# Attention product with the exponentials as stationary weights, V and a column of ones streamed

### What does this kernel compute?

```python
scores = jnp.einsum('bhqd,bhkd->bhqk', q, k) * scale
scores = jnp.where(causal[None, None], scores, -jnp.inf)
m = jnp.max(scores, axis=-1, keepdims=True)
exp_scores = jnp.exp(scores - m)
denom = jnp.sum(exp_scores, axis=-1, keepdims=True)
C = jnp.exp(lobo_log).reshape(1, H, 1, 1)
attn = exp_scores / (denom + C)
y = jnp.einsum('bhqk,bhkd->bhqd', attn, v)
return y.transpose(0, 2, 1, 3).reshape(b, t, H * DH) @ Wo
```

### What was edited?

The product now has a 128 x 128 block of PT (keys x queries) as weights and streams 65 columns: V of one head and a column of ones that is stored beside it. So queries are on partitions, the row sum is the 65th column, and the separate sums are gone. At the end of a unit (one head, 512 queries) VectorE adds the constant to the sums, takes reciprocals and multiplies at eviction; the result is stored as bf16 (256 columns of a unit), and the FFN stage loads each tile with one transposing DMA. The copy of the transposed maxima moves from VectorE to ScalarE. PT shrinks from 44 to 12 blocks, since a product needs only one head's block, and the lag of the product from 48 to 31 steps.

```diff
+VW = DH + 2
-    V = sb("V", [128, NST * E], BF16, att)
+    V = sb("V", [128, NST * H * VW], BF16, att)
+    V3 = V[:].rearrange("p (n e) -> p n e", e=VW)
+                    vown.count(vector.memset(V3[:, :, DH:DH + 1], 1.0))
-    NPT = 44
-    LE, LX, LP, LT = 26, 18, 48, 6
+    NPT = 12
+    LE, LX, LP, LT = 26, 18, 31, 6
     NMAIN = 80 * NPAIR
-    NSTEP = NMAIN + LP + 42
+    NSTEP = NMAIN + LP + 3
...
-                    for hd in range(2):
-                        a = E * j + 64 * (2 * p + hd)
+                    for t in range(max(0, j - 4 * Q), 4):
                         mm = tensor.matmul(
-                            out=S[64 * hd:64 * hd + 64,
-                                  512 * 6 + off:512 * 7],
-                            lhsT=V[:, a:a + 64], rhs=pt(p, Q, hd, j, off),
-                            start=(j == 0), stop=(j == 4 * Q + 3))
-                    mm.then_inc(p_done, 1)
-
-                def sums(p, Q, jj):
...
+                            out=S[:, 512 * (6 + hd) + 65 * t:
+                                  512 * (6 + hd) + 65 * t + 65],
+                            lhsT=pt(p, Q, hd, j, 128 * t, 128 * t + 128),
+                            rhs=V3[:, H * j + 2 * p + hd, 0:65],
+                            start=(j == 0 and t == 0), stop=(j == 4 * Q + 3))
                     mm.then_inc(p_done, 1)
...
+                def normalize(n, p, Q, hd):
+
+                    U = 8 * (NPAIR * s + p) + 2 * Q + hd
+                    h = 2 * p + hd
+                    o3 = S[:, 512 * (6 + hd):512 * (6 + hd) + 260].rearrange(
+                        "q (i e) -> q i e", i=4)
+                    vector.wait_ge(p_done, n + 1)
+                    need(vector, o_sb, U - 1)
+                    vector.tensor_scalar(
+                        out=den[U % 2][:, 0:4].unsqueeze(2),
+                        in0=o3[:, :, 64:65],
+                        scalar1=c16[:, h:h + 1], scalar2=None,
+                        op0=ALU.add).then_inc(o_den, 1)
+                    vector.wait_ge(o_den, U + 1)
+                    vector.reciprocal(den[U % 2][:, 4:8],
+                                      den[U % 2][:, 0:4]).then_inc(o_rec, 1)
+                    vector.wait_ge(o_rec, U + 1)
+                    need(vector, o_out[U % 2], 16 * (U // 2))
+                    vector.tensor_tensor(
+                        oS[U % 2][:].rearrange("q (i e) -> q i e", i=4),
+                        o3[:, :, 0:64],
+                        den[U % 2][:, 4:8].unsqueeze(2).to_broadcast(
+                            [128, 4, 64]), ALU.mult).then_inc(o_sb, 1)
...
-                        vector.tensor_copy(
-                            out=QT[P % 2][hd][96:128, 512 * Q:512 * (Q + 1)],
-                            in_=S[96:128, 2048:2560]).then_inc(m_row, 1)
...
-                        vector.tensor_copy(out=uS[B % 2][:],
-                                           in_=bank(6)).then_inc(u_sb, 1)
...
+                        scalar.copy(
+                            out=QT[P % 2][hd][96:128, 512 * Q:512 * (Q + 1)],
+                            in_=S[96:128, 2048:2560]).then_inc(m_row, 1)
...
-                        scalar.copy(out=dS[B % 2][:],
-                                    in_=bank(7)).then_inc(d_sb, 1)
...
+                            out=a_scr[s, 4 * Q:4 * Q + 4, :,
+                                      a:a + 64].rearrange("i q e -> q i e"),
+                            in_=oS[U % 2][:].rearrange(
+                                "q (i e) -> q i e", i=4)).then_inc(
+                                    o_out[U % 2], 16)
...
-                need(sync, f_aT, t - 1)
-                sync.dma_start(
-                    out=uT[t % 2][:].rearrange("p (k t) -> p k t", k=8),
-                    in_=u_scr[s, i]).then_inc(f_u_in[t % 2], 16)
...
+                need(sync, f_o_ps, t - 1)
+                sync.dma_start_transpose(
+                    out=aT[t % 2][:].rearrange("p (k t) -> p k t", k=8),
+                    in_=a_scr[s, i]).then_inc(f_aT[t % 2], 16)
...
-                gpsimd.tensor_tensor(aT[t % 2][:], uT[t % 2][:],
-                                     rT[t % 2][:], ALU.mult).then_inc(f_aT, 1)
```

More of the change, by code:

```diff
@@ L73, in build_program @@
     din("wo", [E, E], F32)
-    din("lobo8", [128, 1], F32)
+    din("lobo16", [128, H], F32)
     din("wgT", [E, INNER], F32)
@@ L83, in build_program @@
     out_d = nc.dram_tensor("out", [SEQ, T, E], F32, kind="ExternalOutput").ap()
-    u_scr = dscr("u_scr", [SEQ, NST, 128, NPAIR, 128], F32)
-    den_scr = dscr("den_scr", [SEQ, 8, 4, NPAIR, 256], F32)
-    r_scr = dscr("r_scr", [SEQ, NST, 2, NPAIR, 128], F32)
+    a_scr = dscr("a_scr", [SEQ, NST, 128, E], BF16)
     w8_scr = dscr("w8_scr", [3, 128, 32768], FP8)
@@ L126, in build_program @@
     c_onesf = sb("sb_c_onesf", [128, 128], F32)
[L127 to L130, removed]
+    lb16 = sb("lb16", [128, H], F32)
+    c16 = sb("c16", [128, H], F32)
     accb = sb("accb", [128, 96], F32)
@@ L144, in _ @@
             for name, buf in (("c_ident", c_ident), ("c_mask", c_mask),
-                              ("c_onesf", c_onesf), ("lobo8", lb8)):
+                              ("c_onesf", c_onesf), ("lobo16", lb16)):
                 sync.dma_start(out=buf[:], in_=d[name]).then_inc(const_in, 16)
@@ L151, in _ @@
             scalar.wait_ge(const_in, 16 * 4)
-            scalar.activation(out=c8[:], in_=lb8[:],
+            scalar.activation(out=c16[:], in_=lb16[:],
                               func=AF.Exp).then_inc(lobo_exp, 1)
@@ L304, in stage_prologue @@
             wob = [sb("wob_%d" % b, [128, E], BF16, sc) for b in range(2)]
-        else:
-            dn = [sb("dn%d" % b, [128, 256], F32, sc) for b in range(2)]
         P0 = NPAIR * s
@@ L333, in _ @@
                 load_wq(sync, P0)
-                if s == 1:
-                    sums_load(sync, 0, dn)
                 for i in range(NST):
@@ L365, in _ @@
                         sync.wait_ge(a_wo_out[b], 16 * 4)
-                else:
-                    sums_store(sync, 0, dn)
             @blk.gpsimd
@@ L473, in _ @@
                 if s == 1:
-                    sums_invert(vector, 0, dn)
                     for wi in range(3):
@@ L507, in evict @@
                         scalar.wait_ge(a_v_ps, NST * s + i + 1)
-                        scalar.copy(out=V[:, E * i:E * (i + 1)],
-                                    in_=S[:, 2048:3072]).then_inc(a_v, 1)
+                        scalar.copy(
+                            out=V3[:, H * i:H * (i + 1), 0:DH],
+                            in_=S[:, 2048:3072].rearrange(
+                                "p (h e) -> p h e", e=DH)).then_inc(a_v, 1)
                 if s == 0:
@@ L609, in build_program @@
                 if n == 79 or m_items[n + 1][0:2] != m_items[n][0:2]}
[L612 to L628, removed]
+    e_end = {n: e_items[n][0:2] for n in range(80)
+             if n == 79 or e_items[n + 1][0:2] != e_items[n][0:2]}
     def stream(x, lag, count=NMAIN):
@@ L638, in build_program @@
     p_done = sem("p_done")
-    u_sb, u_out = sem("u_sb"), sems("u_out", 2)
-    d_sb, d_out = sem("d_sb"), sems("d_out", 2)
+    o_den, o_rec, o_sb, o_out = (sem("o_den"), sem("o_rec"), sem("o_sb"),
+                                 sems("o_out", 2))
     w_in, w_abs = sems("w_in", 4), sem("w_abs")
@@ L678, in stage_attention @@
                for b in range(2)]
-        uS = [sb("uS%d_%d" % (s, b), [128, 512], F32, sc) for b in range(2)]
-        dS = [sb("dS%d_%d" % (s, b), [128, 512], F32, sc) for b in range(2)]
+        oS = [sb("oS%d_%d" % (s, b), [128, 256], BF16, sc) for b in range(2)]
+        den = [sb("den%d_%d" % (s, b), [128, 8], F32, sc) for b in range(2)]
         wr = [sb("wr%d_%d" % (s, b), [128, 1024], F32, sc) for b in range(4)]
@@ L686, in bank, with pt @@
             return S[:, 512 * b + off:512 * b + w]
-        def pt(p, Q, hd, j, off=0):
+        def pt(p, Q, hd, j, off=0, end=512):
             n = (80 * p + e_pos[(Q, hd, j)]) % NPT
-            return PT[:, 512 * n + off:512 * (n + 1)]
+            return PT[:, 512 * n + off:512 * n + end]
         def projected(x, lag):
@@ L726, in _ @@
                     at = stream(x, LP + 2)
[L727 to L730, removed]
-                        sync.dma_start(
[L732 to L746, removed]
+                    if at and at[1] in e_end:
+                        P = NPAIR * s + at[0]
+                        Q, hd = e_end[at[1]]
+                        U = 8 * P + 2 * Q + hd
+                        a = 64 * (2 * at[0] + hd)
+                        sync.wait_ge(o_sb, U + 1)
+                        sync.dma_start(
+                            out=a_scr[s, 4 * Q:4 * Q + 4, :,
[3 more added lines that the diff above has]
+                                    o_out[U % 2], 16)
                     if s == 1 and x - 5 in piece_at:
@@ L754, in _ @@
                 for b in range(2):
-                    sync.wait_ge(u_out[b], 16 * 2 * NPAIR * (s + 1))
```

(127 more changed lines are left out.)

### What did one profiled run look like?

How to read it: one execution, slowest core, us unless ns; L and a number is a source line. 1 busy time by engine, 2 the same in 40 slices (tenths; PEclk the granted TensorE clock), 3 DMA queues, 4 the chain that set the end, 5 groups by cost and what they waited for, 6 DMA issues and landing times. The chain is left out here.

```text
span 3157.0 us, 52373 instructions; the slowest of 8 cores (3147.6 to 3157.0 us)
## 1 busy us (share of the span) xinstructions
PE 2864.3 (91%) x15010; PEld 1181.8 (37%) x15010; DVE 1939.8 (61%) x3111; ACT 1223.7 (39%) x2062; POOL 650.8 (21%) x1060
## 2 busy tenths in 40 slices
PE   2789999999478999999938999999999999999997
PEld 0233333333123333333313444444444444444443
DVE  5377777777337777777715556556555655655552
ACT  1257777777225777777722111111111111111110
POOL 1333333331024555554300000000000000000000
PEclk9889999999788999999969999999999999999998
DMA  8443333323624444443562233233323323332321
GB/s 228 126 121 108 108 105 99 105 92 95 164 60 128 127 128 123 126 125 115 155 202 63 62 85 78 58 87 76 78 64 84 77 59 86 77 76 65 84 57 47
DMA packets 335312, 315.76 MB, mean 100 GB/s; under 512 B 213056, under 2 KB 286400, under 8 KB 334016
## 3 DMA queue, kind: packets, MB, share of 16 engines
q1 hardware_dynamic: 335040, 312.41, 36.8%
HBM read 212.99 MB, written 49.02 MB: 83 GB/s over the span
## 5 line engine op out<-in xcount | busy, mean ns | idle before, releaser
L903 DVE TENSOR_REDUCE nmx<-S 128x1 f32<-128x512 f32 (+3 forms) x1280 | 766.0, 609 | 276.1 <-PE S L770 156.7
L954 ACT ACTIVATE PT<-S 128x512 bf16<-128x512 f32 (+3 forms) x1280 | 665.5, 531 | 329.3 <-PE S L786 156.3
L1244 ACT ACTIVATE gates<-psG,fg 128x1024 f32<-128x1024 f32 x128 | 142.6, 1114 | 928.4 <-PE psG L1193 928.0
L770 PE MATMUL S<-KT,QT 96*128 96x512 bf16 (+3 forms) x1280 | 460.0, 360 | 35.8 <-DVE nmx L903 27.1
L1193 PE MATMUL psG<-w8g,xqT 128*128 128x512 fp8e4 x2048 | 464.3, 380 | 25.1 <-DMA xqT<-xq 13.4
L786 PE MATMUL S<-QT,KT 128*128 128x512 bf16 (+3 forms) x1280 | 445.3, 348 | 39.6 <-ACT PT L954 37.7
L1193 PE MATMUL psU<-w8u,xqT 128*128 128x512 fp8e4 x2048 | 464.5, 380 | 15.4 <-DVE gup L1304 15.4
L1211 PE MATMUL psD<-w8d,gqT 128*128 128x512 fp8e4 x2048 | 449.6, 380 | 13.0 <-DMA gqT<-gupq 13.0
L1304 DVE TENSOR_TENSOR gup<-psU,gates 128x1024 f32<-128x1024 f32 x128 | 156.5, 1223 | 405.1 <-PE psU L1193 405.1
L243 PE MATMUL S<-w8g,w8u 128*128 128x512 bf16 x1024 | 370.4, 380 | 6.4 <-DVE qtmp L258 6.4
L1225 POOL TENSOR_TENSOR aT<-uT,rT 128x1024 bf16<-128x1024 f32 x32 | 78.9, 2465 | 1343.1 <-DMA rT<-r_scr 1343.1
(11 more groups left out here) (103 smaller groups left out, 2812.8 us busy)
## 6 DMA issues: line engine op xcount, KB each, us to landing
wr<-wgT SPq DMA_DIRECT2D x64, 512.0 KB, 4.4
wr<-wuT SPq DMA_DIRECT2D x64, 512.0 KB, 4.2
wr<-wdT SPq DMA_DIRECT2D x64, 512.0 KB, 3.9
xb<-x SPq DMA_DIRECT2D x32, 512.0 KB, 5.4
w8u<-wqp SPq DMA_DIRECT2D x16, 1024.0 KB, 8.3
u_scr<-uS SPq DMA_DIRECT2D x64, 256.0 KB, 2.5
uT<-u_scr SPq DMA_DIRECT2D x32, 512.0 KB, 4.4
rT<-r_scr SPq DMA_DIRECT2D x64, 256.0 KB, 6.0
```

The lines of the kernel that those rows point to most:

```text
L770: mm = tensor.matmul(out=bank(n % 2, w), lhsT=QT[P % 2][hd][0:96, 128 * i:128 * i + 128], rhs=KT[P % 2][hd][0:96, 512 * c:512 * c + w], st ...
L903: vector.tensor_reduce(out=nmx[U % 2][:, a:a + 1], in_=bank(n % 2, w), axis=AX.X, op=ALU.max, negate=True).then_inc(m_max, 1)
L954: scalar.activation(out=pt(p, Q, hd, j, off), in_=bank(2 + n % 2, 512, off), func=AF.Exp).then_inc(e_exp, 1)
L1244: scalar.activation(out=gates[u % 2][:], in_=psG[:], func=AF.Silu, scale=fg[:, t:t + 1]).then_inc(f_gate, 1)
```

### How long did it take before?

| | |
|---|---|
| time, median of 3 runs | 3158.66 us (3157.17 to 3178.49) |
| the profiled execution | 3158.57 us, span 3157.0 us on the slowest core |
| busy over the span | PE 2864.3 us (91%), VectorE 1939.8 (61%), ScalarE 1223.7 (39%), GpSimd 650.8 (21%) |
| granted clock, mean | 0.966 to 0.968 on all cores |
| VectorE's row maxima (L903) | 1,280 of 609 ns, 766.0 us |
| ScalarE's exponentials (L954) | 1,280 of 531 ns, 665.5 us |
| product matmuls (L824) | 259.5 us over the span |
| product, sums and zeroing (L824, L850, L840), all widths, 400 to 700 us | 62.1 + 37.1 + 1.6 = 100.8 us |
| VectorE's copies of the transposed maxima (L924) and of the product (L939), 400 to 700 us | 31 of 697 ns, 15 of 687 ns |
| ScalarE's weight pieces (L982), first sequence | 1,051 ns each, and 192 ns to read the accumulator |

### What happened to the run time?

Run time went down by 2.6%.

The changed kernel takes 3082.25 us against 3157.91 us for the kernel before, measured beside each other: ratio 0.9744, 95% interval 0.9693 to 0.9795, about 76 us less. The ratio is formed from fast runs alone (one run of the changed kernel, 3155.45 us, was slow: the cores of one die showed a granted clock of 0.94), so it is not exactly the quotient of the two medians. The profiled execution spans 3078.5 us on its slowest core (3157.0 before); the mean granted clock is 0.966 to 0.969 on all cores, as before.

A forecast was written before the change was run, and what follows sets the result against it. TensorE was taken to bound attention: 420 us removed, 220 to 260 added, 160 to 200 saved, of which 115 arrive, plus a few us at most from the FFN, giving 3,040 us, range 2,950 to 3,150.

The forecast's parts named there:

- That TensorE bounds the attention stages: Attention stages: TensorE sets the pace, in the first busy 596.6 of 610 us, against VectorE 470.2 and ScalarE 442.7.
- The cost of the new chain: Attention, TensorE: 4,352 added matmuls of 65 columns, each with its own weight load, at 0.05 to 0.06 us, 220 to 260 us.
- the strongest way to the other side: Attention chains: loads do not overlap, 0.13 us a link, 566 us against 420, about 3,300 us; slower by over 1% 0.15.
- The work removed: Attention, TensorE: the old product and row sums, a third of the busy window, make 420 us over about 1,250 us.
- What TensorE saves: Attention stages: removed work less the added chain leaves TensorE 160 to 200 us less.
- What arrives: Attention steps: VectorE and ScalarE stay near 0.72 us a step; steps fall from 0.95 to 0.86, 115 us less over 1,280.
- The FFN: FFN stage: bound by its own matmuls; one transposed load for three loads and a GpSimd multiply gives a few us at most.

### Why was the prediction right in direction and range, and the gain two thirds of the forecast?

The change made the kernel about 76 us faster (ratio 0.9744); 118 us less were forecast, 3,040 us in a range of 2,950 to 3,150.

**Main cause.** The exchange of the product and the separate row sums for short chains takes at least 130 us from TensorE's stream in the attention stages. By so much their 1,280 pipeline steps (640 for each sequence) differ between the two kernels when ScalarE's pieces of FFN weights are cut from 1,024 columns to 1 and 16 and VectorE's maxima are taken over half the columns in both: 1,211 against 1,081 us (the whole kernels took 3115.6 and 2969.4 us). With the full work of those two engines less than half of it is left, 61.5 us, because TensorE then waits for them: its idle time in the two stages grows from 37 to 123 us, and its waits for the exponentials and the maxima from 34 to 116 us. Another 17 us come from outside the steps.

**That TensorE bounds the attention stages: right before the change, no longer after.** Before, it was busy for 608 of 626 us. After, leaving out 2,688 of the 4,352 new short matmuls, an estimated 86 us of work, gained only about 20 us.

**The cost of the new chain: mis-sized, on the careful side.** The prediction took 0.05 to 0.06 us a link (one 65-column matmul with its load) from two 128-column matmuls, 220 to 260 us for 4,352. Four links of 65 columns, each with its own 128 x 128 load, start the next stream 0.12 to 0.13 us after their own start, about 0.03 us a link. Behind a 64-column stream of the projections, where the first load waits, a full chain costs 0.25 us instead of 0.12 (medians of 164 and 680 chains). Over the steps that is some 165 us. So the strongest way to the other side, loads that follow one another at 0.10 us, did not happen. The Trainium skill's page "TensorE: Matmul & The Clock Gate", section "Back-to-back issue gap", gives two figures for short matmuls: an isolated gap of N / 2.4 + 2.5 ns, by which 65 columns take an estimated 29.6 ns, and about 81 ns per matmul for a sustained stream of load and matmul pairs at N = 128. This trace agrees with the first (about 32 ns a link, at a granted clock of 1.00 there, the 2.4 GHz level). It does not bear out the second, though no chain in a step is longer than four links: by 81 ns a link the chain would have been an estimated 353 us, about what it replaced.

**The work removed: mis-sized, on the hopeful side.** 420 us were counted from the busy time of the old product and sums. Busy time of matmuls includes modelled ends that overlap what runs next (a full-width matmul is recorded with 0.38 us and followed after 0.21 to 0.22); what counts is from start to start. A full-width item of the old product took 0.43 us so counted, and part of that was the load of the 64-column halves, which did not run under the stream before. Read item by item in this way (from the start of the stream before an item to the start of the one behind it, less the time of that stream), the old product and sums of the 1,280 steps come to about 350 us. The Trainium skill's page "TensorEngine Tiling (Array Packing)", section "Restrictions", says that column tiling disables the fast weight load. That fits the loads of the old 64-column halves, before which the loading of weights sat idle for 86.5 us in the first stage, against 25.3 us before those of the new chain, but no run here separates it from other causes.

**What TensorE saves: close to the forecast by luck.** The forecast was 160 to 200 us. The reading item by item gives 350 - 165, about 185 us, and the steps of the two kernels with both other engines relieved show at least 130. But about 70 us too much had been counted as removed and 55 to 95 us too much as added, and the two errors cancel by chance.

**What arrives: the step of the prediction that failed.** It put VectorE and ScalarE near 460 us of work per stage, which is what the trace shows (461 and 468), and let the steps fall from 0.95 to 0.86 us, without a row that shows what the waits for these engines would cost. The steps fell from 0.98 (0.95 was read from a window shorter than the 640 steps) to 0.92 and 0.94 us: 61.5 us saved over 1,280 steps instead of 115. TensorE's waits for the other two, 34 us in the two stages before, came to 116 us. An average of 0.72 us per step says little when the work is uneven and TensorE can be only two items ahead, because each of the two engines has two PSUM banks for the scores that it reads. At one place in the trace ScalarE's copy of a row of maxima and a weight piece right behind it, 1.83 us together, stopped TensorE for 1.27 us. In the changed kernel, cutting the weight pieces took 143 us of work off ScalarE and gained 53 us; halving the maxima took 276 us off VectorE and gained 31 us; both at once gained 113 us, more than the sum. So neither alone sets the pace, and each hides part of the other's waits. That the limit of two banks is what turns uneven work into waits is argued from the code and the timeline; more banks were not tried.

**The move of the copies of the maxima (row copies) to ScalarE: right to do, and worth about 20 us.** The prediction gave it no price of its own. With these copies alone put back on VectorE the kernel took 3103.7 us (0.9814 against 0.9744), and waiting for VectorE in the first stage rose from 20.8 to 49.9 us while waiting for ScalarE fell from 33.7 to 10.2. The copy is also shorter on ScalarE (577 ns, against 697 on VectorE).

**The FFN: right.** It was to give a few us; from the first gate matmul to the end it gave 4.3 us. Another 9.5 us came in the passage from attention to FFN and 3.7 us around the second prologue, which the prediction left out.

### To carry to other kernels

Cost a stream of matmuls from start to start, with the loads that are not hidden, and not from the busy time of its line. When the engine that sets the pace gets cheaper, do not only compare it with the averages of the next ones, but look at their longest run of consecutive operations against the number of buffers between them: here a run of 1.83 us, and not the mean of 0.72 us a step, stood behind the wait that is shown. That more buffers would remove such waits was not tried. To find out how much a change took from one engine, relieve the others equally in both versions and compare those; a single relief shows only a part when several engines take turns.

### What had not been expected of the hardware

Weight loads of 128 x 128 bf16 that are recorded with 97 ns each (4,352 of them) did not limit a chain of matmuls that start about 30 ns apart: four matmuls span 0.28 us in the record. Loads of 64 columns beside each other in the array, by contrast, began about 0.1 us after the stream before them had run (0.31 us after its start, where 0.21 to 0.22 is the spacing of full-width streams), and so did the first 128-column load behind them: a chain of four behind such a stream cost 0.25 us instead of 0.12. Stores of 128-byte runs (64 bf16 per query and head) and a transposing load from device memory took the place of larger transfers with no visible cost: the transposing load landed in 3.4 us (median of 32), and from the first gate matmul to the end the FFN took 1489.7 us against 1494.0.
